# Head of a two-layer graph network on Trainium2: conv2's first two streams and first step split by batch, tile 0 as unit 3 of 0 to 4, a new order of loads and engine work, and low parts of streams placed one round later

## The chip, the cores and the metric

The kernel runs as one program on all 8 cores of one Trainium2 chip. Each core computes 2 of the 16 batches, with no exchange between cores. The metric is the device time in microseconds (us) of the slowest core. A core has five engines that each work through their own instruction list in order: PE (matmuls), DVE (vector operations), ACT (copies, scalings and functions), POOL (small work and accumulating DMAs) and SP (which issues loads and stores). They wait for each other through counting semaphores.

## The reference

`x` is (16, 1024, 256), one batch has 1024 nodes of 256 values. Layer 0 changes only the first 25 nodes of each batch. Layer 1 takes the result through a convolution branch, a message branch and a gated update. Cut to what matters:

```python
def layer0(x, adj):                       # on the first 25 nodes
    for g, idx in enumerate(GROUPS):      # five groups of nodes
        h = relu(norm(adj[idx]) @ (x[idx] @ W1[g]) + b1[g])
        fused[idx] += softmax(fusion_w)[g] * relu(norm(adj[idx]) @ (h @ W2[g]) + b2[g])
x = layernorm(x + layer0(x, adj))
h = relu(bn1(conv1(x)))                   # 1 tap
h = bn2(conv2(h))                         # 17 taps over the nodes, 256 to 256 channels
x_conv = relu(h + x)
x_nmp = (exp(-dist(x)) ) @ relu(x @ w_msg.T + b_msg)
out = layernorm(x + gated_update(x_conv, x_nmp, x))
```

## The kernel before

**Splitting.** Matmuls take each operand as a high part (the value cast to fp32r) and a low part (the value minus its high part). A product is three matmuls, high by high, high by low and low by high (`products`, L85). ACT makes most high parts by a cast, DVE the low parts by a subtraction, so each low part waits for its high part.

**Layer 0.** On PE the five groups go through `project(k)` (x W1), `transpose_adj`, `hidden(k)`, `support(k)` (h W2) and `group_out(k)`. They share four PSUM banks in the order of the list `FILLS` (L266): a step may write its bank when the step four places before has been read. ACT reads the banks (`read_sup1`, `relu_group`, `read_sup2`, `weight_out`), and DVE adds the weighted outputs into `fusedT` (`add_out`). `fuse` (L1044 in the trace) transposes the sum back with four transposes, and DVE adds it to tile 0 of x (L881).

**Layer norm, transposes and conv1, in units.** A core's x has 2 batches of 8 tiles of 128 nodes. `UNITS` and `PHASES` (L278 to 284) cut them into five units: 0 and 1 are tiles 4 to 7 of batch 0 and of batch 1, 2 and 3 are tiles 1 to 3 of each, 4 is tile 0 of both. Only tile 0 needs layer 0. A unit goes through `load_x` (SP), `norm` (DVE: statistics), `rstd_of` (POOL: a power and a product), `scale_x` (ACT), `transposes` (PE), `high_x` (ACT), `low_x` (DVE), `conv1` (PE, 12 matmuls) and `relu_h` (ACT), which writes `h`.

**conv2.** The 17 taps are arranged as a fast algorithm: 12 steps (`SUMS`), each with taps of its own and one of nine input streams, which are sums or differences of `h` (`Dt`). Step n on PE is `conv2(n)`, 36 matmuls of 512 columns (24 in step 9). It needs the taps' low part (`taps_low(n)`, DVE, behind `taps_high(n)`, ACT), the stream's low part, and the earlier results out of its bank (`sums(n - 2)`, DVE). Steps 0 and 1 use stream 0, step 2 stream 1, step 3 stream 2, steps 4 and 5 stream 3, then one new stream for each of steps 6, 7, 8 (8 and 9 share one), 10 and 11. Three slots hold streams, so a new stream is computed in round n of the table `STREAM_AT`, when the last step that used its slot is through: rounds 2, 3, 4, 6, 7 and 8 for streams 3 to 8.

The taps come as even and odd halves that are added first (`sum_pairs`; the sum for step 0 is L871, cast to its high part at L874). Streams 0 and 1 and step 0 are cut along the nodes: an early piece (columns 34 and up, all but tile 0) and a late piece (0 to 34). `first_difference`, `second_sum`, `high_early`, `low_early` and their late twins make the pieces. PE runs `conv2_early(0)` (18 matmuls of 444 columns), `conv1(4)`, `conv2_early(1)` (18 more) and `conv2_late` (36 matmuls of 68 columns).

**Order.** All orders are written out by hand, one list for each engine. On DVE round n of the loop (L913 to 933) is: `sums(n - 1)`, sometimes `add_up`, `taps_low(n + 1)`, then `stream` and directly behind it `low_d`, in rounds 5 and 9 `inner_difference`, in round 2 the low parts of three constants (`nodes_early`). On ACT round n is: `first_sums` (rounds 1 and 2: copies of steps 0 and 1 out of PSUM), in round 2 `high_d(2)`, `taps_high(n + 1)`, `high_d` of a new stream, in round 2 the constants' high parts, in rounds 4 and 5 two copies of `y`. `first_sums(1)` waits for the end of step 1.

```python
                        taps_low(n + 1)
                    if n in STREAM_AT:
                        stream(STREAM_AT[n])
                    if n in STREAM_AT:
                        low_d(STREAM_AT[n])
```

Behind conv2 come the message products, the exponentials and the gated update (`nodes_stage`), which the change doesn't touch.

Of the kernel before, what the change touches and what calls it, by code (L numbers as in the profile page):

```python
# [16 lines left out]
P = 128  # L17
NCORES = 8
NB, N, D = 16, 1024, 256
B = NB // NCORES  # L20
DC = D // P
# [67 lines left out]
def whole_program(nc, t):  # L89
# [5 lines left out]
    with ExitStack() as ctx:  # L95
# [7 lines left out]
        def region(size):  # L103
# [127 lines left out]
        gs0 = m.sem("first_pairs_summed")  # L231
        gs = m.sem("pairs_summed")
# [7 lines left out]
        de = m.sem("D_early_ready")  # L240
        deh = m.sem("D_early_hi_ready")
        del_ = m.sem("D_early_lo_ready")
        dla = m.sem("D_late_ready")
        dlah = m.sem("D_late_hi_ready")
        dlal = m.sem("D_late_lo_ready")
# [20 lines left out]
        FILLS = [(w[0], int(w[1])) for w in "U0 U1 U2 T0 U3 H0 U4 H1 S0 H2 H3 S1 H4 S2 S3 O0 S4 O1 O2 O3 O4 F0".split()]  # L266
        ACT_FILLS = [w for w in FILLS if w[0] in "UHS"]
        ACT_READS = [(w[0], int(w[1])) for w in "U0 U1 U2 U3 H0 U4 H1 H2 S0 S1 H3 H4 S2 S3 S4".split()]
# [3 lines left out]
        NE, EDGE = 2, (PAD + P) // 4  # L272
        EARLY, LATE = (EDGE, DW), (0, EDGE)
# [4 lines left out]
        PHASES = [((0,), range(4, 8)), ((1,), range(4, 8)), ((0,), range(1, 4)), ((1,), range(1, 4)), ((0, 1), range(0, 1))]  # L278
# [4 lines left out]
        UNITS = [((0,), range(4, 8), 4), ((1,), range(4, 8), 8), ((0,), range(1, 4), 11), ((1,), range(1, 4), 14),  # L283
                 ((0, 1), range(0, 1), 16)]
        NU = len(UNITS)
        X1_STORES = 16 * sum(len(u[0]) for u in UNITS)

# [39 lines left out]
        with nc.Block() as block:  # L327
            @block.sync
            def _(sp):
# [16 lines left out]
                load_w1(3)  # L346
                load_x(0)
                load_w1(4)
                sp.dma_start(w1stage[:], t["conv1_w"]).then_inc(cl, 16)
                sp.dma_start(bn[:], t["bn"]).then_inc(cl, 16)  # L350
                load_w2(0)
# [3 lines left out]
                load_x(2)  # L355
                load_x(3)
                load_w2(3)
                load_w2(4)
                load_x(4)
# [60 lines left out]
            def _(act):  # L420
                def taps_high(n):

                    src, inner = tap_source(n)
                    if n == 1:
                        act.wait_ge(gs, 1)
                        act.wait_ge(wh, 1)
# [66 lines left out]
                def high_early(k, i):  # L493

                    act.wait_ge(de, DC * k + (1 + i if k == 0 else DC))
                    ch, at = slice(2 * i, 2 * i + 2), slice(*EARLY)
                    nc.scalar.copy(Dhi[:, k, ch, :, at], Dt[:, k, ch, :, at]).then_inc(deh, 1)

                def high_late(k):

                    act.wait_ge(dla, k + 1)
                    at = slice(*LATE)
                    nc.scalar.copy(Dhi[:, k, :, :, at], Dt[:, k, :, :, at]).then_inc(dlah, 1)
# [33 lines left out]
                for k in range(4):  # L537
                    read_sup1(k)
                relu_group(0)
                read_sup1(4)  # L540
                scale_x(0)
                relu_group(1)
                relu_group(2)
                read_sup2(0)
                act.wait_ge(cl, 32)
                nc.scalar.copy(w1hi[:], w1stage[:]).then_inc(cw, 1)
                high_x(0)
                scale_x(1)
                act.wait_ge(wm, 1)
                nc.scalar.activation(wexp[:, :], fw, ACT.Exp, bias=wmax[:, :], accum_out=wsum[:, :]).then_inc(we, 1)  # L550
                high_x(1)
                read_sup2(1)
# [1424 lines left out]
```

## Time and profile before

| what | value |
|---|---|
| time, median of 3 runs | 373.09 us (366.51 to 373.1) |
| the profiled execution | 365.85 us |
| its span on the slowest core (core 5) | 364.1 us |
| spans of the eight cores | 360.6 to 364.1 us |
| PE, DVE, ACT, POOL busy | 329.7, 277.4, 153.8, 36.9 us |
| DMA moved, mean rate | 36.64 MB, 101 GB/s |

The profile is one execution of the program, shown on its slowest core. Times count from the start of its span. A timeline row gives the start, the length, the engine, the line, the operation and its operands, and in brackets how long the engine was idle before it and what ended that. A matmul's end is modelled, so rows of PE overlap a little, and PE's busy time is no measure of its load. The chain that ended last is followed back from the last instruction, at each piece to what released it.

### The profile page before, as it was taken

The numbers are of one execution on the slowest core, as the hardware profiler recorded it, in microseconds if no ns is written. First come the engines' busy times: TensorE is split into PE (matmuls) and PEld (weight loads), VectorE is DVE, ScalarE is ACT, GpSimd is POOL, SyncE is SP. The second block draws the span as 40 slices with busy tenths as digits, with TensorE's granted clock in tenths as the row PEclk, the third lists the DMA queues.
The fourth block names the chain that finished last, engine by engine and source line by source line (L and its number), as shares of the span: only waits on it lengthen the run. The fifth ranks groups of instructions, "written<-read, shape, count | busy, mean of one in ns | idle before, by whom it ended". The sixth has DMA issues, their size and how long they took to land.

```text
span 364.1 us, 4603 instructions; the slowest of 8 cores (360.6 to 364.1 us)
## 1 busy us (share of the span) xinstructions
PE 329.7 (91%) x1605; PEld 260.8 (72%) x1605; DVE 277.4 (76%) x525; ACT 153.8 (42%) x259; POOL 36.9 (10%) x61
## 2 busy tenths in 40 slices
PE   1999959999788989899979999998999989989992
PEld 0366859988666867568756876896888768768882
DVE  0536487969987988899899686877677787796875
ACT  0377865342338133572568336443323424312111
POOL 1132020000102001300000000000000000000442
PEclk9999997899999999999999999998999999999997
DMA  7999960000174806209577213003213312001110
GB/s 165 291 307 285 355 231 31 0 2 0 29 151 86 167 1 121 54 0 221 157 229 186 77 43 88 15 24 102 78 43 88 87 43 60 29 29 31 54 36 29
DMA packets 17572, 36.64 MB, mean 101 GB/s; under 512 B 2506, under 2 KB 8139, under 8 KB 17548
## 3 DMA queue, kind: packets, MB, share of 16 engines
q1 hardware_dynamic: 15816, 30.75, 28.5%
q0 software_dynamic: 1296, 5.51, 8.0%
q8 instruction: 13, 0.21, 0.2%
q10 hardware_dynamic: 436, 0.08, 0.1%
q14 instruction: 11, 0.09, 0.1%
HBM read 26.89 MB, written 4.19 MB: 85 GB/s over the span
## 4 chain that ended last, share of the span: by engine, by line
PE 52%; DVE 27%; issue 9%; ACT 7%; DMA 2%; POOL 1%; POOLq 0%; DVEq 0%; SPq 0%; ACTq 0%
PE f_pY L85 32%; PE f_pT L85 6%; PE f_pH L85 4%; DVE Alo L1624 3%; PE f_pY L1003 3%; DVE Dlo L727 3%; PE f_pY L1023 3%; ACT Dhi L511 2%; DVE wlo L755 2%; DMA w<-in_l_w 2%; ACT E L1481 2%; PE f_pY L1013 1%; DVE rz L1646 1%; DVE Dt L774 1%; PE f_pT L956 1%
## 5 line engine op out<-in xcount | busy, mean ns | idle before, releaser
L85 PE MATMUL f_pY<-Dhi,whi 128*128 128x512 f32 (+2 forms) x152 | 60.9, 401 | 5.6 <-DVE wlo L755 4.6
L85 PE MATMUL f_pY<-Dlo,whi 128*128 128x512 f32 (+2 forms) x152 | 59.8, 394 | 0.0
L85 PE MATMUL f_pY<-Dhi,wlo 128*128 128x512 f32 (+2 forms) x152 | 59.6, 392 | 0.0
L85 PEld LDWEIGHTS f_pY<-Dhi,whi 128*128 128x128 f32 x152 | 29.7, 195 | 13.6 <-DVE wlo L755 6.2
L1618 DVE TENSOR_TENSOR E<-E,adj 128x512 f32<-128x512 f32 x32 | 22.0, 688 | 21.1 <-ACT E L1481 21.1
L85 PEld LDWEIGHTS f_pY<-Dhi,wlo 128*128 128x128 f32 x152 | 29.7, 195 | 6.3
L85 PEld LDWEIGHTS f_pY<-Dlo,whi 128*128 128x128 f32 x152 | 29.7, 195 | 6.0 <-issue 0.2
L1517 ACT ACTIVATE th<-rz 128x512 f32<-128x512 f32 x16 | 10.1, 633 | 52.1 <-DVE rz L1646 52.1
L511 ACT CAST Dhi<-Dt 128x1036 fp32r<-128x1036 f32 x14 | 14.1, 1055 | 41.4 <-DVE Dt L777 14.3
L85 PE MATMUL f_pY<-Ahi,msgh 128*128 128x512 f32 x64 | 26.3, 411 | 4.8 <-DVE Alo L1624 4.8
L85 PE MATMUL f_pY<-Ahi,msgl 128*128 128x512 f32 x64 | 25.6, 400 | 0.0
L85 PE MATMUL f_pY<-Alo,msgh 128*128 128x512 f32 x64 | 25.3, 396 | 0.0
L727 DVE TENSOR_TENSOR Dlo<-Dt,Dhi 128x1036 fp32r<-128x1036 f32 x14 | 16.7, 1234 | 10.2 <-ACT Dhi L511 10.2
L1415 POOL TENSOR_TENSOR n_rstd<-n_veps,half 128x1 f32<-128x1 f32 x16 | 8.7, 544 | 149.7 <-DVE n_veps L1680 149.7
L1481 ACT ACTIVATE E<-f_pH 128x512 f32<-128x512 f32 x32 | 18.6, 592 | 11.8 <-PE f_pH L1785 11.7
L1524 ACT ACTIVATE nn<-n_arg 128x256 f32<-128x256 f32 x16 | 6.7, 418 | 39.8 <-DVE n_arg L1661 39.8
L1624 DVE TENSOR_TENSOR Alo<-E,Ahi 128x512 fp32r<-128x512 f32 x32 | 21.9, 683 | 0.0
L85 PE MATMUL f_pY<-whhh,xhi 128*128 128x512 f32 (+1 forms) x56 | 20.2, 360 | 1.9 <-DVE rz L1646 1.4
L1492 ACT CAST Ahi<-E 128x512 fp32r<-128x512 f32 x32 | 19.6, 613 | 1.4 <-DVE E L1618 1.4
L85 PE MATMUL f_pY<-wihh,chi 128*128 128x512 f32 (+1 forms) x52 | 18.0, 346 | 2.0 <-DVE ylo L1631 2.0
L85 PEld LDWEIGHTS f_pY<-Ahi,msgh 128*128 128x128 f32 x64 | 12.2, 191 | 10.2 <-DVE Alo L1624 8.2
L85 PE MATMUL f_pY<-whhh,xlo 128*128 128x512 f32 (+1 forms) x56 | 19.2, 343 | 0.0
(228 smaller groups left out, 802.3 us busy)
## 6 DMA issues: line engine op xcount, KB each, us to landing
adj<-in_adjT SPq DMA_DIRECT2D x32, 256.0 KB, 3.5
w<-in_l_w SPq DMA_DIRECT2D x10, 512.0 KB, 12.7
even<-in_conv_w SPq DMA_DIRECT2D x3, 768.0 KB, 20.3
odd<-in_conv_w SPq DMA_DIRECT2D x3, 768.0 KB, 22.6
y<-xlo POOLq DMA_DIRECT2D x4, 512.0 KB, 6.5
n_x<-x_scratch SPq DMA_DIRECT2D x16, 128.0 KB, 2.9
out<-outt SPq DMA_DIRECT2D x16, 128.0 KB, 1.9
even<-even POOLq DMA_DIRECT2D x2, 768.0 KB, 5.9
```

The lines of the kernel that those rows point to most:

```text
L85: last = nc.tensor.matmul(out, a, b, start=start and k == 0, stop=stop and k == len(steps) - 1)
L511: nc.scalar.copy(Dhi[:, a, ch, :, 0:DW], Dt[:, a, ch, :, 0:DW]).then_inc(dh, 1)
L727: nc.vector.tensor_tensor(Dlo[:, a, ch, :, 0:DW], Dt[:, a, ch, :, 0:DW], Dhi[:, a, ch, :, 0:DW].bitcast(F32), ALU.subtract).then_inc(dl, 1)
L755: nc.vector.tensor_tensor(wlo[:, n % 2], src, whi[:, n % 2].bitcast(F32), ALU.subtract).then_inc(wo, 1)
L1003: ins = nc.tensor.matmul(bank_of("U", k)[0:GR, :], x0T[:, c, :], w1[k][:, c, :], start=c == 0, stop=c == DC - 1)
L1023: ins = nc.tensor.matmul(bank_of("S", k)[0:GR, 0:D], hT[:, k, e, :], w2[k][:, e, :], start=e == 0, stop=e == HC - 1)
L1415: nc.gpsimd.tensor_tensor(rstd[:, :], veps[:, :], half[:, 0:1], ALU.pow).then_inc(g_p, 1)
L1481: nc.scalar.activation(E[:, n % 4], pD[n % 2][:, :], ACT.Exp).then_inc(e_r, 1)
L1492: nc.scalar.copy(Ahi[:, n % 3], E[:, n % 4]).then_inc(ah_r, 1)
L1517: nc.scalar.activation(th[:, :], rz[:, :], ACT.Tanh, scale=0.5).then_inc(th_r, 1)
L1618: nc.vector.tensor_tensor(E[:, n % 4], E[:, n % 4], adj[:, n % 4], ALU.mult).then_inc(a_r, 1)
L1624: nc.vector.tensor_tensor(Alo[:, a], E[:, n % 4], Ahi[:, a].bitcast(F32), ALU.subtract).then_inc(alo_r, 1)
```

## The change

Seven things change, all in the head and in the order of conv2's loop.

- **Units.** Tile 0 of both batches becomes unit 3, and tiles 1 to 3 of batch 1 become unit 4.
- **Split by batch.** Streams 0 and 1 and step 0 are cut by batch instead of by column. `difference_batch`, `sum_batch`, `high_batch` and `low_batch` work on one batch over all columns, and `conv2_batch(b)` is 36 matmuls of 256 columns. Batch 0 needs units 0 to 3, batch 1 also unit 4.
- **PE.** The group steps come first, each group's output as early as its support allows; `fuse` comes before all of conv1; the two halves of step 0 follow conv1.
- **Loads.** `small` (adjacency and masks) first, then w1_0, then `x0T`; w2_0 and the x units before w1_4; the taps in the order 2, 0, 1 instead of 0, 2, 1.
- **ACT and DVE** follow the new order. The sum of tap pair 0 and its cast come behind `norm(4)`; `sum_pairs(2)` and `sum_pairs(1)` come before the first difference.
- **`high_d(2)`** on ACT moves from round 2 to the end of round 1.
- **Low parts delayed.** `low_d` of a stream moves on DVE from directly behind its `stream` to the next round, behind `taps_low`.

```diff
-        PHASES = [((0,), range(4, 8)), ((1,), range(4, 8)), ((0,), range(1, 4)), ((1,), range(1, 4)), ((0, 1), range(0, 1))]
+        PHASES = [((0,), range(4, 8)), ((1,), range(4, 8)), ((0,), range(1, 4)), ((0, 1), range(0, 1)), ((1,), range(1, 4))]
...
+        BATCH_TO = [4, 5]
...
+                sp.dma_start(small[:], t["l0_small"]).then_inc(gl, 16)
+                load_w1(0)
                 sp.dma_start(x0T[:], t["l0_xT"]).then_inc(ld, 16)
-                load_w1(0)
-                sp.dma_start(small[:], t["l0_small"]).then_inc(gl, 16)
...
-                for i in (0, 2, 1):
+                for i in (2, 0, 1):
...
+                def high_batch(k, b):
+
+                    act.wait_ge(de[k], b + 1)
+                    ch = slice(b, None, B)
+                    nc.scalar.copy(Dhi[:, k, ch, :, 0:DW], Dt[:, k, ch, :, 0:DW]).then_inc(deh[k], 1)
...
                     if n == NS - 2:
                         hi_rows(0, 0)
-                    if n == 2:
-                        high_d(2)
                     if 1 <= n < NS - 1:
                         taps_high(n + 1)
+                    if n == 1:
+                        high_d(2)
...
+                def difference_batch(b):
+
+                    v.wait_ge(hr, DC * BATCH_TO[b])
+                    v.wait_ge(gm, PROJECTED)
+                    ch, S, lo, hi = slice(b, None, B), h4[:, :, 1::2, :], slice(0, DW), slice(1, DW + 1)
+                    nc.vector.tensor_tensor(Dt[:, 0, ch, :, lo], S[:, ch, :, lo], S[:, ch, :, hi],
+                                            ALU.subtract).then_inc(de[0], 1)
...
+                def low_batch(k, b):
+
+                    v.wait_ge(deh[k], b + 1)
+                    ch = slice(b, None, B)
+                    nc.vector.tensor_tensor(Dlo[:, k, ch, :, 0:DW], Dt[:, k, ch, :, 0:DW],
+                                            Dhi[:, k, ch, :, 0:DW].bitcast(F32), ALU.subtract).then_inc(del_[k], 1)
...
                 v.wait_ge(fadd, 1)
+                norm(3)
+                v.wait_ge(x_ld[4], 16)
                 norm(4)
+                low_x(2)
+                sum_pairs(0)
+                sum_pairs(2)
+                low_x(3)
+                v.wait_ge(gs[0], 1)
+                nc.vector.tensor_copy(whi[:, 0], tap_source(0)[0]).then_inc(wh, 1)
+                sum_pairs(1)
+                low_x(4)
                 v.wait_ge(pads, 2)
+                difference_batch(0)
                 taps_low(0)
+                low_batch(0, 0)
+                difference_batch(1)
+                sum_batch(0)
+                low_batch(0, 1)
+                sum_batch(1)
...
                         taps_low(n + 1)
+                    if n - 1 in STREAM_AT:
+                        low_d(STREAM_AT[n - 1])
                     if n in STREAM_AT:
                         stream(STREAM_AT[n])
-                    if n in STREAM_AT:
-                        low_d(STREAM_AT[n])
...
+                def conv2_batch(b):
+
+                    if b == 0:
+                        pe.wait_ge(wo, 1)
+                        pe.wait_ge(fadd, 1)
+                    pe.wait_ge(del_[0], b + 1)
+                    for co in range(DC):
+                        for ci in range(DC):
+                            ins = conv2_steps(0, ci, co, b)
+                        if b == B - 1:
+                            ins.then_inc(c2, 1)
...
+                transposes(2)
+                fuse(0)
                 conv1(0)
...
                 conv1(1)
                 transposes(3)
-                group_out(4)
                 conv1(2)
-                fuse(0)
+                transposes(4)
                 conv1(3)
-                transposes(4)
-                conv2_early(0)
                 conv1(4)
-                conv2_early(1)
-                conv2_late()
+                conv2_batch(0)
+                conv2_batch(1)
```

PE around `fuse` (the row that reads `fusedT`), before:

```order
L85 MATMUL f_pH<-xhi,w1hi 128x384
L85 MATMUL f_pH<-xlo,w1hi 128x384
L85 MATMUL f_pH<-xhi,w1lo 128x384
L1044 MATMUL f_pY<-ident,fusedT 128x128 x4
L85 MATMUL f_pH<-xhi,w1hi 128x384
```

and now:

```order
L992 MATMUL f_pY<-w_4_75,hT 64x256 x4
L1003 MATMUL f_pY<-nadjT,sup_86 128x64 x4
L925 MATMUL f_pT<-ident,x_65 128x128 x6
L1013 MATMUL f_pY<-ident,fusedT 128x128 x4
L85 MATMUL f_pH<-xhi,w1hi 128x512
L85 MATMUL f_pH<-xlo,w1hi 128x512
```

`fuse` stood behind conv1 of units 0 to 2 (here the last of unit 2, 384 columns) and stands now directly behind the group outputs (`sup`) and the transposes of unit 2, ahead of conv1 of unit 0.

ACT from the high part of tap 1 (`whi<-pairs`) on; `M` is a copy of a step's result out of PSUM, `Dhi<-Dt` the high part of a stream. Before:

```order
L435 ACTIVATE whi<-pairs 128x1536
L503 CAST Dhi<-Dt 128x8x34
L519 ACTIVATE M_63<-f_pY 128x512 x2
L435 ACTIVATE whi<-pairs 128x1536
L519 ACTIVATE M_63<-f_pY 128x512 x2
L511 CAST Dhi<-Dt 128x4x259 x2
L435 ACTIVATE whi<-pairs 128x1536
L511 CAST Dhi<-Dt 128x4x259 x2
```

and now:

```order
L431 ACTIVATE whi<-pairs 128x1536
L493 CAST Dhi<-Dt 128x2x2x259 x2
L509 ACTIVATE M_63<-f_pY 128x512 x2
L431 ACTIVATE whi<-pairs 128x1536
L501 CAST Dhi<-Dt 128x4x259 x2
L509 ACTIVATE M_63<-f_pY 128x512 x2
L431 ACTIVATE whi<-pairs 128x1536
L501 CAST Dhi<-Dt 128x4x259 x2
```

The high part of stream 2 (`Dhi`, 128x4x259 x2, the first of the two) stood behind both pairs of copies and stands now behind the high part of tap 2, ahead of the copies of step 1.

DVE in rounds 2 and 3 of the loop: `Dt<-Pt` is a stream, `Dlo` its low part, `wsel` and `wml` low parts of constants, `M` the sums of step 2, `wlo` the low part of tap 4. Before:

```order
L774 TENSOR_TENSOR Dt<-Pt 128x8x259
L727 TENSOR_TENSOR Dlo<-Dt,Dhi 128x4x259 x2
L1581 TENSOR_TENSOR wsel<-wse,wseh 128x24
L1581 TENSOR_TENSOR wml<-wmstg,wmh 128x256 x2
L816 TENSOR_TENSOR M_63<-M_63,f_pY 128x512 x4
L755 TENSOR_TENSOR wlo<-even,whi 128x1536
L776 TENSOR_TENSOR Dt<-Pt 128x4x259
```

and now:

```order
L751 TENSOR_TENSOR Dt<-Pt 128x8x259
L1544 TENSOR_TENSOR wsel<-wse,wseh 128x24
L1544 TENSOR_TENSOR wml<-wmstg,wmh 128x256 x2
L793 TENSOR_TENSOR M_63<-M_63,f_pY 128x512 x4
L732 TENSOR_TENSOR wlo<-even,whi 128x1536
L704 TENSOR_TENSOR Dlo<-Dt,Dhi 128x4x259 x2
L753 TENSOR_TENSOR Dt<-Pt 128x4x259
```

The low part of stream 3 stood directly behind the stream and stands now behind the low part of the tap, with the constants and the sums in between. Rounds 3, 4, 6, 7 and 8 change in the same way.

## Rows read from the trace of the kernel before

**Rows 1.** Chain that ended last, from the start: start us, us, what
```profile
7.94 7.26 PE f_pY L1003 x12
...
32.14 2.77 PE f_pH L85 x12
...
44.16 0.66 PE f_pT L956 x6
...
45.21 2.17 PE f_pH L85 x12
47.38 0.55 PE f_pY L1044 x4
...
50.06 1.48 POOL rstd L388
...
55.00 5.79 PE f_pY L85 x18
60.79 1.43 PE f_pH L85 x12
```

**Rows 2.** DVE's timeline: start us, us, engine line op out<-in xcount [idle before <-releaser]
```profile
8.99 0.48 DVE L837 TENSOR_TENSOR A<-small 64x320 f32<-64x320 f32 x1 [8.99 <-DMA small<-in_l_small]
...
29.70 1.07 DVE L631 BATCH_NORM_STATS2 stats<-x 128x6 f32<-128x256 f32 x3
...
42.62 1.02 DVE L660 TENSOR_TENSOR xlo<-f_pT,xhi 128x384 fp32r<-128x384 f32 x2 [0.30 <-ACT xhi L449]
43.56 0.95 DVE L874 CAST whi<-pairs 128x1536 fp32r<-128x1536 f32 x1
...
47.95 0.69 DVE L881 TENSOR_TENSOR x<-x,f_pY 128x512 f32<-128x512 f32 x1 [0.75 <-PE f_pY L1044]
...
81.46 2.39 DVE L727 TENSOR_TENSOR Dlo<-Dt,Dhi 128x1036 fp32r<-128x1036 f32 x2 [3.46 <-ACT Dhi L511]
83.80 1.76 DVE L752 SCALAR_TENSOR_TENSOR wlo<-pairs,whi 128x1536 fp32r<-128x1536 f32 x1
85.48 2.32 DVE L762 TENSOR_TENSOR Pt<-h 128x2080 f32<-128x2080 f32 x1
...
91.27 2.38 DVE L727 TENSOR_TENSOR Dlo<-Dt,Dhi 128x1036 fp32r<-128x1036 f32 x2 [1.13 <-ACT Dhi L511]
...
94.34 2.47 DVE L816 TENSOR_TENSOR M<-M,f_pY 128x512 f32<-128x512 f32 x4
```

**Rows 3.** DVE from 47.9 to 85.5 by line: busy, mean ns | idle before <-releasers
```profile
L755 DVE TENSOR_TENSOR wlo<-pairs,whi 128x1536 fp32r<-128x1536 f32 x2 | 3.5, 1754 | 0.2 <-ACT whi L435 0.2
...
L694 DVE TENSOR_TENSOR Dt<-h 128x900 f32<-128x900 f32 (+1 forms) x3 | 2.6, 873 | 1.9 <-ACT h L459 1.9
L727 DVE TENSOR_TENSOR Dlo<-Dt,Dhi 128x1036 fp32r<-128x1036 f32 x2 | 2.4, 1236 | 3.5 <-ACT Dhi L511 3.5
```

**Rows 4.** PE's timeline before two steps of conv2, and the chain's step 10
```profile
98.53 0.50 PE L85 MATMUL f_pY<-Dhi,whi 128*128 128x512 f32 x1 [1.88 <-DVE wlo L755]
...
118.00 0.50 PE L85 MATMUL f_pY<-Dhi,whi 128*128 128x512 f32 x1 [0.98 <-DVE wlo L752]
...
157.38 8.40 PE f_pY L85 x36
```

**Rows 5.** ACT's timeline in steps 3 and 5 of conv2
```profile
92.22 0.71 ACT L1441 CAST wmh<-wmstg 128x256 fp32r<-128x256 f32 x2
...
112.59 2.19 ACT L526 ACTIVATE y<-xhi,shift 128x1024 f32<-128x1024 f32 x2
```

**Rows 6.** SP's timeline and the DMA view: one load of the taps, us to landing
```profile
23.51 0.78 SPq L362 DMA_DIRECT2D odd<-in_conv_w  x1
...
odd<-in_conv_w SPq DMA_DIRECT2D x1, 768.0 KB, 20.8
```

**Rows 7.** Stretches: us, busy us of each engine (x), PEclk granted, DMA share, GB/s
```profile
54.00:60.00 6.00, 6.00 (x19) 5.49 (x20) 6.00 (x8) 3.38 (x5) 0.00 (x0) 0.53 0.14 46
...
70.00:74.00 4.00, 4.00 (x12) 3.10 (x12) 4.00 (x5) 1.98 (x2) 0.00 (x0) 0.59 0.00 0
```

More of the change, by code:

```diff
@@ L230, in whole_program @@
         pows = m.sem("bn_powered")
-        gs0 = m.sem("first_pairs_summed")
-        gs = m.sem("pairs_summed")
+        gs = [m.sem(f"pairs_summed{k}") for k in range(3)]
         outer_r = m.sem("outer_taps_summed")
@@ L239, in whole_program @@
         pr = m.sem("P_ready")
[L240 to L245, printed above, removed]
+        de = [m.sem(f"D_by_batch_ready{k}") for k in range(2)]
+        deh = [m.sem(f"D_by_batch_hi_ready{k}") for k in range(2)]
+        del_ = [m.sem(f"D_by_batch_lo_ready{k}") for k in range(2)]
         dr = m.sem("D_ready")
@@ L536, in _ @@
                 act.wait_ge(b1l, 32)
-                for k in range(4):
-                    read_sup1(k)
+                read_sup1(0)
+                read_sup1(1)
+                read_sup1(2)
                 relu_group(0)
-                read_sup1(4)
-                scale_x(0)
+                act.wait_ge(wm, 1)
+                nc.scalar.activation(wexp[:, :], fw, ACT.Exp, bias=wmax[:, :], accum_out=wsum[:, :]).then_inc(we, 1)
                 relu_group(1)
                 relu_group(2)
+                read_sup1(3)
@@ L544, in _ @@
                 read_sup2(0)
+                scale_x(0)
+                act.wait_ge(sm, 1)
+                weight_out(0)
+                read_sup2(1)
+                scale_x(1)
+                high_x(0)
+                relu_group(3)
                 act.wait_ge(cl, 32)
                 nc.scalar.copy(w1hi[:], w1stage[:]).then_inc(cw, 1)
[L547 to L550, printed above, removed]
+                read_sup1(4)
@@ L551, in _ @@
+                read_sup2(2)
+                weight_out(1)
                 high_x(1)
-                read_sup2(1)
-                relu_group(3)
                 relu_group(4)
+                weight_out(2)
+                read_sup2(3)
                 scale_x(2)
-                read_sup2(2)
-                read_sup2(3)
-                act.wait_ge(sm, 1)
-                weight_out(0)
+                read_sup2(4)
+                weight_out(3)
+                weight_out(4)
+                high_x(2)
@@ L576, in _ @@
-                for i in range(DC):
-                    high_early(1, i)
+                high_batch(0, 0)
                 relu_h(4)
-                high_late(0)
+                high_batch(0, 1)
                 taps_high(1)
-                high_late(1)
+                high_batch(1, 0)
+                high_batch(1, 1)
                 for n in range(NS):
@@ L672, in sum_pairs @@
                     v.wait_ge(wl[i], 32)
-                    v.wait_ge(gm, len(ACT_FILLS))
-                    nc.vector.tensor_tensor(taps(1, i), taps(0, i), taps(2, i), ALU.add).then_inc(gs, 1)
+                    if i:
+                        v.wait_ge(gm, len(ACT_FILLS))
+                    nc.vector.tensor_tensor(taps(1, i), taps(0, i), taps(2, i), ALU.add).then_inc(gs[i], 1)
                 def outer_taps(a):
```

196 lines of the change are left out of this document (61 added, 135 removed).

## The prediction, made before the changed kernel ran

> **What bounds the kernel now.** I read the granted-clock view first, then the page's slices, then the chain of waits from the start, then the DVE and ACT timelines beside it. The reader is to see three stretches.
>
> From 7.94 to 47.93 the chain lies on PE alone [rows 1]: PE starts when the first group weights land and goes from the small group products to the first convolution and its transposes without a wait. The chain then leaves PE. The four transposes of `fuse` start at 47.38. Behind them come DVE's addition into tile 0, the statistics, POOL's power (1.48 from 50.06), ACT's scaling and the last transposes.
>
> From 47.95 to 85.48 DVE works almost without a gap. Its timeline starts with the addition [rows 2] and its idle time in the stretch is 1.9 + 0.2 + 3.5 = 5.6 [rows 3]. So what releases the second convolution is DVE's string behind `fuse`, and the 3.5 is a wait for ACT. There ACT had the high parts of stream 2 queued behind copies that need step 1 of conv2 to be finished.
>
> From there to about 150 DVE hands out one step after the other. PE waited 1.88 before step 4 and 0.98 before step 6 [rows 4]. DVE itself waits for ACT's high part at each stream, 1.13 at 91.27 [rows 2].
>
> The execution that was profiled took 365.85, with a span of 364.1, so 1.75 lies around the span. I sum against it. It stands beside the lowest of the runs shown (366.51); the median, 373.09, is 7.24 above it, and the same saving on that median is the upper end of my range.
>
> **The change part by part.**
>
> *`fuse` ahead of conv1.* In the chain, conv1 of units 0, 1 and 2 and the transposes of unit 3 stand ahead of `fuse`; now they stand behind it. That takes 2.77 + 2.77 (unit 1 has the same form) + 2.17 + 0.66 = 8.37 from its start [rows 1]. The new load order puts `small` and w1_0 ahead of x0T, 752 KB before PE's first product. As the third load `small` let DVE start at 8.99 [rows 2], where PE starts now at 7.94, so I add 1.05. The bounds are 0 (the two small loads run beside the large one) and 1.05; I take the late one, being the same bytes. `fuse` starts at 47.38 - 8.37 + 1.05 = 40.06. DVE's addition follows 0.57 later, as it does now: 40.63 where it was 47.95.
>
> That needs the group steps to be free of new waits in their new order. The tightest places by the durations are the last two `weight_out` and additions, which end within 0.2 of the fuse. I price nothing there; if that cover fails, DVE's string slips one for one.
>
> *DVE's string from the addition to the low part of tap 3.* It took 85.48 - 47.95 = 37.53. Take off the idle 5.6: the relu of the last unit comes earlier, and ACT's high part of stream 2 no longer stands behind the copies of step 1. Put on what used to lie ahead of `fuse`: the statistics of three tiles (1.07 [rows 2] and about 0.5 of small operations, an estimate: 1.6), two low parts of 384 columns (1.02 each), one sum of taps (1,536 columns, as the 1.76 at 83.80), and the cast of the taps (0.95). That is 6.3. The split by batch replaces pieces by edge of the same total elements; I price it at nothing, with bounds of 0.5 either way. The string becomes 37.53 - 5.6 + 6.3 = 38.2.
>
> One new wait is in it. `difference_batch(0)` needs the relu of unit 3, and ACT reaches that only after two scalings that wait for POOL. With two powers at 1.48 each and a product behind each [rows 1], my count of ACT's work puts it 0.2 to 0.5 after DVE is ready (an estimate); I take 0.5. The low part of tap 3 then ends at 40.63 + 38.2 + 0.5 = 79.3 in place of 85.48: 6.2 earlier.
>
> *Step 0 of conv2 on PE.* Now it starts at 55.00, with the first 18 of its matmuls in 5.79 [rows 1]. It will start later, when the low part of batch 0 is there: by the string some 16.6 after the addition, about 57.3. But it is shorter: 72 matmuls of 256 columns at 1.43/12 = 0.12, 8.6 in all. Then steps 1 to 3 at 8.40 [rows 4] end at 57.3 + 8.6 + 25.2 = 91.1. DVE has step 4 ready only at 92.4 (below), so PE stays hidden with 1.3 to spare.
>
> *Low parts delayed.* In each round DVE did stream, wait, low part, sums, tap; now sums, tap, low part, stream.
>
> Round 3: the stream ends at 91.27 - 1.13 = 90.14 now [rows 2], so at 84.0. DVE's next work is the two low constants, and their casts stand on ACT behind the high parts: 92.22 + 0.71 - 90.14 = 2.8 after the stream [rows 5]. With 0.35 for the constants, 2.4 for the sums [rows 2], 1.7 for the tap and 1.2 for the first half of the low part, step 4 starts at 92.4, 6.1 earlier. Nothing is won there: a wait of 2.8 takes the place of the 1.13. The second half and the stream follow, so stream 4 ends at about 95.9. Now it directly follows the tap that releases step 4 at 98.53, and takes 2.3: 100.8. So 4.9 earlier, 1.3 of the 6.2 given back.
>
> Round 4: ACT needs 2.0 for the high parts and 1.5 for the tap, DVE's sums cover 2.4, and 1.1 of waiting stays, as before.
>
> Round 5: the tap stands on ACT behind the high parts and two copies of y (2.19 [rows 5]); that chain is unchanged, so step 6 starts 4.9 earlier, at 113.1. But the low part, which filled this wait, now stands behind it: 2.34 later from there (81.46 to 83.80 [rows 2]), 2.55 earlier in all.
>
> Rounds 7 and 8: sums and `add_up` cover ACT's 3.5, so 1.13 is won in each, 4.8 at stream 8. From there ACT's chain to step 10 (157.38 [rows 4]) is as before. In the last rounds DVE has one more low part behind a tap, for which I take off 0.3.
>
> The sum: 6.2 - 1.3 - 2.35 + 2 x 1.13 - 0.3 = 4.5. All behind step 11 hangs on it and moves along. 365.85 - 4.5 = 361.3.
>
> *Loads.* The taps that start the string are now loaded third and fourth of six. The fourth was issued at 23.51 and landed 20.8 later [rows 6], at 44.3; DVE wants it about 4.4 after the addition, at 45.0. So 0.7 covers it, and each microsecond later costs one.
>
> **The rivals.**
>
> *The clock falls in the new gaps.* PE now has short gaps between 46 and 57, while it waits for ACT and DVE. In the stretch 54 to 60, behind an idle PE, the granted clock was 0.53, and 0.59 from 70 to 74, behind a run of matmuls of 68 columns [rows 7]; 0.50 is the 1.2 GHz level. If the first batch of step 0 runs there, its 36 matmuls lose what the 18 lost at 55.00: 5.79 against 18 x 0.205 (an estimate from 0.12 for 256 columns) = 3.7, so 2.1. PE has 1.3 to spare, yet ACT's copy of step 1 also releases tap 3. I price 1.7: 363.0. For it: the gaps, about 2 before step 0. Against it: none is as long as the one at 50.
>
> The Trainium skill (TensorE: Matmul & The Clock Gate, Part 1) puts it as "the default state is throttled, and activity releases the throttle". [rows 7] agree: both falls follow stretches with little for PE. By that rule the missing 68-column run would also spare the second fall, and a fall in the new gaps would give the 363.0 of this case.
>
> *The head's gain is kept and the second fall goes with it.* If ACT's casts and copies are not in the way in rounds 3 and 5, 6.2 stays, and the steps at 70 to 74 no longer run at 1.2 GHz on the slowest core, worth up to 1.4 more: 358.2. Against it stands the order on ACT, which the change leaves as it is there.
>
> *Late loads.* If the fourth tap load or the second group weights land 2.5 later in the new order, the string slips by it: 363.8.
>
> *The other side: the low part behind the tap costs its whole length in every round.* Place: the six rounds in which a low part stands behind the low tap on DVE. Price: 2.34 a round, as I count for round 5; six of them are 14, less the head's 6.2: 7.8 slower, 373.7. It decides from the point where ACT's tap comes on average 1.0 a round later than DVE's former order would have had it (6.2/6). For it: ACT has the tap behind the high parts in each round. Against it: only in round 5 are two copies between.
>
> *It doesn't do what it says.* Splitting by batch does not start conv2 earlier: step 0 starts about 2 later. That is in the forecast already.
>
> **How the numbers follow.** Forecast (361.3, its own range 359 to 362.8) 0.46; gain kept (358.2) 0.20; clock (363.0) 0.18; late loads (363.8) 0.10; other side 0.06. About 2%, 7.3, is what a measurement of this kernel tells from no change. The second case alone lies around and beyond it: faster 0.20, slower 0.06, the rest 0.74. The range goes from 357.0 (the second case, less 1.2 for the open 1.05 of the first load) to 368.6 (the saving on the median of the runs shown, 373.09 - 4.5), which takes in the clock and the loads.
>
> **What would show it.** Right: the `fuse` transposes near 40 and DVE's addition near 40.6; DVE without a gap of over 1 from there to 79; the wait for ACT's stream 2 gone; step 4 near 92.4, step 6 near 113; a DVE wait of over 4 before the low tap of step 6, and one of nearly 3 before the low constants. Wrong: a PE wait ahead of `fuse`; the tap sum waiting for its load; a granted clock of 0.5 around 57 to 62; step 4 starting right behind step 3, which would make PE the bound.

## The result, and the profile after

| what | before | changed |
|---|---|---|
| median (runs) | 369.8 us (4) | 361.95 us (4, 360.34 to 362.44) |
| profiled execution | 365.85 us | 360.34 us |
| its span, slowest core | 364.1 us (core 5) | 358.5 us (core 7) |
| spans of the eight cores | 360.6 to 364.1 us | 355.3 to 358.5 us |

The ratio is 0.9864, with a 95% interval of 0.9826 to 0.9902: 5.0 us faster, less than the 2% bound. The forecast was 361.3.

The chain that ended last, core 7 of the changed kernel, answers to [rows 1] (start us, us, what):

```profile
8.75 6.11 PE f_pY L972 x8
...
15.25 1.86 PE f_pY L972 x4
17.11 2.82 PE f_pY L982 x24
19.93 2.95 PE f_pY L972 x4
...
42.66 5.51 PE f_pH L85 x24
...
57.46 0.71 DVE Dlo L695
...
113.99 25.88 PE f_pY L85 x99
```

L972 is a group projection, four matmuls each. The first eight take 6.11 where the four at 15.25 take 1.86. The second group's weights are not the reason: their load, issued at 2.42, took 8.1 to land, and the fifth matmul starts only at 12.22 (weight loads of PE, PEld; the DMA view and the timeline):

```profile
w<-in_l_w SPq DMA_DIRECT2D x1, 512.0 KB, 8.1
...
12.22 0.23 PEld L972 LDWEIGHTS f_pY<-w,x0T 128*64 128x64 f32 x1 [0.62 <-issue]
13.07 0.23 PEld L972 LDWEIGHTS f_pY<-w,x0T 128*64 128x64 f32 x1 [0.62 <-issue]
```

The eight start 0.76 to 0.91 apart, only the last one 0.43 behind the one before it, and the four at 15.25 again about 0.43 apart. So PE begins at half the rate, and the kernel before begins in the same way. The granted clock of this stretch reads 1.00, so its rows don't show why.

L982 is a `hidden` step. The four matmuls behind the 24 of L982 take 2.95. From 113.99 to 139.87 the chain lies on PE, not on DVE.

DVE's timeline answers to [rows 2]:

```profile
42.70 0.69 DVE L850 TENSOR_TENSOR x<-x,f_pY 128x512 f32<-128x512 f32 x1 [0.75 <-PE f_pY L1013]
...
78.58 1.75 DVE L729 SCALAR_TENSOR_TENSOR wlo<-pairs,whi 128x1536 fp32r<-128x1536 f32 x1
80.25 2.31 DVE L739 TENSOR_TENSOR Pt<-h 128x2080 f32<-128x2080 f32 x1
...
87.10 0.18 DVE L1544 TENSOR_TENSOR wsel<-wse,wseh 128x24 fp32r<-128x24 f32 x1 [2.19 <-ACT wseh L1404]
...
100.29 1.76 DVE L732 TENSOR_TENSOR wlo<-even,whi 128x1536 fp32r<-128x1536 f32 x1 [1.08 <-ACT whi L431]
...
112.18 1.76 DVE L729 SCALAR_TENSOR_TENSOR wlo<-even,whi 128x1536 fp32r<-128x1536 f32 x1 [4.35 <-ACT whi L431]
```

Between 42.70 and 80.25 no row has a wait: the 1.9 and 3.5 of [rows 3] are gone. The two waits forecast for rounds 3 and 5 are there, 2.19 and 4.35. PE's timeline answers to [rows 4]; the last row but one is the first matmul of step 6:

```profile
54.83 0.41 PE L85 MATMUL f_pH<-xhi,w1hi 128*128 128x384 f32 x1 [1.47 <-DVE xlo L650]
...
58.84 0.35 PE L85 MATMUL f_pY<-Dhi,whi 128*128 128x256 f32 x1 [1.68 <-DVE Dlo L695]
...
93.52 0.47 PE L85 MATMUL f_pY<-Dhi,whi 128*128 128x512 f32 x1 [0.65 <-DVE Dlo L704]
...
113.99 0.79 PE L85 MATMUL f_pY<-Dhi,whi 128*128 128x512 f32 x1 [3.28 <-DVE wlo L729]
114.58 0.63 PE L85 MATMUL f_pY<-Dlo,whi 128*128 128x512 f32 x1
```

The granted clock, in stretches with the columns of [rows 7]:

```profile
20.00:24.00 4.00, 4.00 (x8) 1.39 (x8) 1.75 (x12) 1.60 (x6) 1.22 (x2) 0.57 1.00 395
54.00:60.00 6.00, 3.49 (x22) 3.23 (x23) 6.00 (x7) 2.32 (x4) 0.00 (x0) 1.00 0.01 3
70.00:74.00 4.00, 4.00 (x19) 3.24 (x18) 4.00 (x4) 2.43 (x2) 0.00 (x0) 1.00 0.01 4
112.00:120.00 8.00, 6.01 (x15) 4.75 (x16) 7.40 (x7) 3.71 (x4) 1.74 (x2) 0.57 1.06 199
```

Both falls of [rows 7] are gone, on all eight cores. Two others have come: at 20 to 24 (cores 1, 6 and 7) and at 112 to 120 behind the wait of 3.28 (seven of eight cores).

The 5.6 by which the span is shorter split at two marks, which every core has: DVE's addition behind `fuse`, and the first product of the message stage. On core 5 before they stand at 47.95 and 181.39, on core 7 now at 42.70 and 177.25. So the addition comes 5.25 earlier, the stretch from there to the message stage is 1.11 longer (133.44 to 134.55), and the rest is 1.46 shorter (182.71 to 181.25). The last part is a late clock fall, in the message stage: all eight cores have it in the execution before (247 to 254), and cores 0 and 4 alone in this one (243 to 247). There the rest takes 182.7 and 182.9, on the other six 181.1 to 181.2.

The middle stretch is the finest measure that these traces give. In the changed kernel it is 134.55 to 134.59 on every core; in the kernel before it is 130.7 to 130.9 on four cores and 132.4 to 133.6 on the four that have the second fall (66 to 74). The experiments are read by it:

| kernel | addition to message stage, us | ratio to before (95%) |
|---|---|---|
| before | 130.68 to 133.57 | 1 |
| changed | 134.55 to 134.59 | 0.9864 (0.9826 to 0.9902) |
| changed, control | 134.54 to 134.62 | 0.985 (0.9815 to 0.9885) |
| low parts behind their streams | 133.47 to 133.51 | 0.9845 (0.9822 to 0.9868) |
| before, low parts delayed | 131.84 to 135.10 | 0.9978 (0.9962 to 0.9995) |
| `fuse` behind two units | 134.54 to 136.21 | 1.0007 (0.9989 to 1.0026) |
| step 0 whole | 138.94 to 140.04 | 1.001 (0.9988 to 1.0032) |
| filler before step 6 | 134.55 to 134.62 | 0.9857 (0.9805 to 0.9909) |
| tap 6 cast early | 130.12 to 130.16 | 0.9737 (0.9714 to 0.976) |
| the same, low parts direct | 134.26 to 134.61 | 0.9882 (0.9848 to 0.9917) |
| hidden steps apart | 134.58 to 134.60 | 0.9867 (0.9839 to 0.9894) |
| before, edge mixed | 131.06 to 132.52 | 0.9935 (0.9911 to 0.9959) |
| x0T first | 134.56 to 134.89 | 0.9923 (0.9894 to 0.9953) |
| three edits of order | 128.02 to 128.07 | 0.9697 (0.9658 to 0.9737) |

All ratios leave out runs in which some cores were held at a lower clock (among the four before, the two at 373.1), and as cores 6 and 7 were so held in the profiled execution of "hidden steps apart" (0.81 from 14 to 177), its numbers here and below are those of the other six.

### The profile page after: what moved, and what is told of

It is laid out like the page before. It is cut to its first block, busy times and chain, and to the rows that moved or that the text cites. A ratio compares the mean times of both kernels' runs of the same rounds, so it can differ in the third digit from the quotient of the medians.

```text
span 358.5 us, 4597 instructions; the slowest of 8 cores (355.3 to 358.5 us)
## 1 busy us (share of the span) xinstructions
PE 325.8 (91%) x1605; PEld 256.9 (72%) x1605; DVE 276.6 (77%) x522; ACT 153.0 (43%) x257; POOL 36.7 (10%) x61
## 4 chain that ended last, share of the span: by engine, by line
PE 53%; DVE 26%; issue 9%; ACT 8%; DMA 2%; POOL 1%; SPq 0%; POOLq 0%; DVEq 0%; ACTq 0%
PE f_pY L85 33%; PE f_pT L85 6%; PE f_pY L972 4%; PE f_pH L85 3%; DVE Alo L1587 3%; PE f_pY L992 3%; DVE Dlo L704 2%; DMA x0T<-in_l_xT 2%; ACT E L1444 2%; ACT Dhi L501 2%; DVE wlo L729 1%; DVE rz L1609 1%; PE f_pY L982 1%; ACT whi L431 1%; DVE Dt L757 1%
## 5 line engine op out<-in xcount | busy, mean ns | idle before, releaser
L85 PE MATMUL f_pY<-Dhi,whi 128*128 128x512 f32 (+1 forms) x152 | 59.2, 390 | 5.6 <-DVE wlo L729 3.3
L85 PE MATMUL f_pY<-Dlo,whi 128*128 128x512 f32 (+1 forms) x152 | 58.3, 384 | 0.0
L85 PE MATMUL f_pY<-Dhi,wlo 128*128 128x512 f32 (+1 forms) x152 | 58.2, 383 | 0.0
L972 PE MATMUL f_pY<-w,x0T 128*64 128x512 f32 x20 | 13.0, 796 | 8.7 <-DMA x0T<-in_l_xT 8.7
```

What stands on the lines that cost most here:

```text
L85: last = nc.tensor.matmul(out, a, b, start=start and k == 0, stop=stop and k == len(steps) - 1)
L972: ins = nc.tensor.matmul(bank_of("U", k)[0:GR, :], x0T[:, c, :], w1[k][:, c, :], start=c == 0, stop=c == DC - 1)
```

## The experiments

**What the parts of the change are worth.** First the head: `fuse` put back behind two units of the first convolution.

```diff
                 transposes(2)
-                fuse(0)
                 conv1(0)
                 conv1(1)
+                fuse(0)
```

> The changed kernel with fuse on PE behind the first convolution's units 0 and 1, all else as changed. Theory A (all of the head's gain hangs on when fuse starts, one for one): fuse 5.5 later (2 x 2.77, near 45 to 47.5), DVE's addition, step 0 and every later step 5.5 later, 5.0 to 6.0 us slower than the changed kernel, so no faster than the kernel before. Rival B (PE's 3.3 before step 6 takes up most of it): 0 to 2.5 slower. Rival C: PE's longer wait behind fuse lets the clock fall as well: 7 to 8 slower.

Ratio 1.0007, as slow as the kernel before; against the 0.985 of the control (the changed kernel, run again beside this one) that is 1.6%, 5.8 us. The middle stretch stays 134.54 to 134.61 on five cores, so there all of it comes from the start of `fuse`. On the other three it is 135.9 to 136.2: PE's gap behind `fuse` brings clock falls at 46 to 60 on every core, and there one at 62 to 70 too. Theory A, with a trace of C on three cores.

Then step 0 as one step behind both batches, with the second wait on the low parts:

```diff
-                conv2_batch(0)
-                conv2_batch(1)
...
-                for n in range(1, NS):
+                for n in range(NS):
```

> The changed kernel with step 0 of the second convolution as one step of 36 matmuls of 512 columns behind the low parts of both batches, in place of 72 of 256. Theory A (PE would be late): step 0 from about 62.3 to 70.7 where it was 58.84 to 67.5; step 1's end, for which the cast of tap 3 waits, is 2.6 to 3.2 later, and so the low part of tap 3 and steps 4 and 6: 2.4 to 3.0 us slower than the changed kernel, up to 5.5 if the gap of 5 on PE before step 0 lets the clock fall. Rival B (PE is hidden behind DVE): within 1.0 of the changed kernel.

1.001 to the control's 0.985 is 5.9 us, past A's upper end of 5.5; the stretch is 4.4 to 5.5 longer, and six of the eight cores have the late fall as well. PE's row before the step, and the clock behind it, on core 1:

```profile
62.26 0.77 PE L85 MATMUL f_pY<-Dhi,whi 128*128 128x512 f32 x1 [5.17 <-DVE Dlo L695]
```

```profile
62.00:68.00 6.00, 5.74 (x14) 4.52 (x15) 6.00 (x7) 2.23 (x3) 0.00 (x0) 0.50 0.01 3
```

So the step is both late and run at half clock. The split by batch keeps PE's gaps at 1.47 and 1.68, and with those no core's clock fell.

Third, the low parts, in the changed kernel and in the kernel before:

```diff
-                    if n - 1 in STREAM_AT:
-                        low_d(STREAM_AT[n - 1])
                     if n in STREAM_AT:
                         stream(STREAM_AT[n])
+                    if n in STREAM_AT:
+                        low_d(STREAM_AT[n])
```

> The changed kernel with each low part of a stream again directly behind its stream on DVE; the rest as changed. Theory A (the time comes from the head alone, and the delay of the low parts gives some of it back: a wait for the constants' casts in round 3 and a low part behind the late tap in round 5): every step from 4 on stands 5.2 earlier than in the kernel before, so step 4 near 93.3, a wait of about 1.1 on PE before step 5, step 6 near 112.9 (113.99 in the changed kernel, slowest core), the first products of the message stage 1.0 earlier; 1.0 us faster than the changed kernel. Rival B (the delay is worth its hidden wait of 1.13 in each of six rounds): 3 to 6 us slower than the changed kernel.

The stretch is 1.07 shorter, as A said, with PE waits of 0.45, 1.21, 0.99 and 1.52 before steps 4, 5, 6 and 8. The ratio, 0.9845, lies between the control's 0.985 and what A asks for (0.982), and can't tell them apart; six of its eight cores had the late clock fall at 242 to 252 in the profiled execution, which adds 1.5, and two of the changed kernel's. B is out.

> The kernel before with only the delay of the low parts in the loop. Theory A: a wait of nearly 3 before the low constants, a wait of over 4 before the low tap of step 6, and the hidden waits of 1.13 in rounds 7 and 8 make it 1 us slower than the kernel before (0 to 2 slower). Rival B (the delay alone is worth 1.13 in each of six rounds): 3 to 6 us faster than the kernel before.

The waits of 2.19 and 4.35 are there in this kernel too. On the two cores without a second fall the stretch grows from 130.7 to 131.9, 1.1 as expected. But the time came out 0.2% shorter (0.8 us), against A's sign. One of its eight cores had the late fall, in the kernel before all eight; the rest behind the message mark takes 181.1 to 181.4 on seven cores against 182.65 to 182.83. The stretch bears A out, the time does not, and why the late fall came less often is open.

**The wait in round 5.** ACT casts tap 6 before the high part of stream 5 and the copies of `y`:

```diff
-                    if 1 <= n < NS - 1:
+                    if 1 <= n < NS - 1 and n != 5:
                         taps_high(n + 1)
                     if n == 1:
                         high_d(2)
+                    if n == 4:
+                        taps_high(6)
```

> The changed kernel with ACT's cast of step 6's taps moved ahead of the high part of stream 5 and the copies of y. Theory A (the order on ACT in round 5 costs PE its wait of 3.28 before step 6): DVE's wait of 4.35 before the low tap falls under 0.5, step 6 starts right behind step 5 near 110.8 in place of 113.99, steps 7 and 8 follow, and 2.0 to 3.3 of it is there at the end: 2 to 3.3 us faster than the changed kernel. Rival B (the waits before steps 9 and 10 hang on ACT's and DVE's own strings, which this does not shorten): PE's gain is given back there, within 0.7 of the changed kernel. Rival C (the sum of these taps by POOL's DMAs is not there before 104.7 and holds up ACT): the stream's high part is late, no gain or up to 1 slower.

0.9737 to the control's 0.985: 4.1 us faster, and the stretch is 4.43 shorter, more than A's 3.3. DVE's row has no wait now (core 5):

```profile
107.11 1.75 DVE L731 SCALAR_TENSOR_TENSOR wlo<-even,whi 128x1536 fp32r<-128x1536 f32 x1
```

What came back is DVE's wait of 4.35, not PE's of 3.28; the clock fall at 110 to 120 went as well. Which of the two counted was tried with matmuls that only fill PE's wait:

```diff
+                    if n == 6:
+                        for _f in range(14):
+                            nc.tensor.matmul(pT[0][:, :], xhi[:, 0, 0, 0:P], xhi[:, 0, 0, 0:4 * P], start=True, stop=True)
                     pe.wait_ge(wo, n + 1)
```

> The changed kernel with 14 matmuls of 512 columns added on PE between steps 5 and 6, whose results nobody reads; they stand in the wait of 3.3 and take nothing away from it. Theory A (PE's wait lets the clock fall, and the fall makes step 6 about 2.5 longer; but DVE's string, late by its own wait of 4.35, is the bound right behind): the clock stays 1.00 at 110 to 120 on every core, step 6 takes 8.4 in place of 10.9, and the time is 0.3 to 1.2 us shorter than the changed kernel. Rival B (the fall is the larger part of what round 5 costs): 2 to 3 us shorter. Rival C (the fall does not hang on the wait): the clock falls again, no gain.

PE's timeline on core 3, the filler and the next two marks:

```profile
111.14 3.35 PE L1050 MATMUL f_pT<-xhi 128*128 128x512 f32 x14
114.58 0.50 PE L85 MATMUL f_pY<-Dhi,whi 128*128 128x512 f32 x1
114.92 0.39 PE L85 MATMUL f_pY<-Dlo,whi 128*128 128x512 f32 x1
...
133.20 0.47 PE L85 MATMUL f_pY<-Dhi,whi 128*128 128x512 f32 x1 [1.55 <-DVE Dlo L704]
```

```profile
112.00:120.00 8.00, 7.91 (x34) 6.14 (x34) 6.92 (x6) 4.24 (x4) 2.28 (x3) 1.00 1.07 201
```

The fall is gone on every core: it hung on the wait. And nothing is won, not even A's 0.3: the stretch is 134.57 again. A wait of 1.55 for DVE's low part stands before step 8 instead. The fall of step 6 cost nothing, since DVE, 4.35 late, was the bound behind it.

> The changed kernel, unaltered, as a control beside the runs of this group, for the spread of its clock falls over cores. Theory A: the granted clock falls behind PE's wait of 3.3 before step 6 on every core (110 to 120), in the head (18 to 24) on some cores, and on no core at 46 to 74; ratio to the kernel before 0.983 to 0.990. Rival B: the fall at 110 to 120 is a chance of one execution and is missing on several cores.

The head's falls are on five cores here, and the one behind the wait on six of eight (seven of eight in the first execution), so "on every core" was too much. The gaps of 1.5 and 1.7 at 53 to 59 brought none on sixteen cores.

With the early cast, the low parts directly behind their streams once more:

> The changed kernel with step 6's tap cast early on ACT, and with the low parts directly behind their streams as before. Theory A (the delay of the low parts pays only once the late cast is out of the way: without the delay DVE's waits of 1.13 for ACT stand in the open in rounds 3 to 8): steps 4, 5 and 6 each behind a PE wait of about 1, step 6 1.3 later than with the delay; 1.5 to 4 slower than the early cast with the delay (356.7), so 358.2 to 360.7. Rival B (PE has the slack, the delay is worth nothing either way, as in the pair without the early cast): within 1.0 of 356.7.

5.3 us slower than with the delay by the ratios (0.9882 to 0.9737), 4.3 by the stretch, more than A's 4. DVE's wait for stream 5's high part is not 1.13 but more, and ACT's timeline (core 1) shows why:

```profile
108.37 2.39 DVE L706 TENSOR_TENSOR Dlo<-Dt,Dhi 128x1036 fp32r<-128x1036 f32 x2 [2.77 <-ACT Dhi L501]
```

```profile
105.91 1.49 ACT L431 ACTIVATE whi<-even 128x1536 fp32r<-128x1536 f32 x1 [6.74 <-DMA even<-even]
107.30 2.00 ACT L501 CAST Dhi<-Dt 128x1036 fp32r<-128x1036 f32 x2
```

The early cast waits for POOL's sum of these taps and holds up the high part behind it, which is rival C of the earlier run, in this order only. PE waits 0.45, 1.20, 1.69 and 1.51 before steps 4, 5, 6 and 8 on this core, where the delayed order waits 0.67 and 0.64 before 4 and 8. So the delay costs 1.1 in the changed kernel and is worth 4.3 when the cast is out of the way.

**The clock and narrow matmuls.** The three `hidden` steps of 8 matmuls of 64 columns were set apart on PE (`FILLS`, ACT's reads likewise):

```diff
-U0 U1 T0 U2 H0 H1 H2 U3 S0 S1 O0 S2 H3 U4 O1 H4 O2 S3 S4 O3 O4 F0
+U0 U1 T0 U2 H0 U3 H1 S0 H2 S1 O0 S2 H3 U4 O1 H4 O2 S3 S4 O3 O4 F0
```

> The changed kernel with the three steps of 8 matmuls of 64 columns, which stand side by side on PE (24 matmuls), set apart by a group projection and a support step. Theory A (the fall of the granted clock at 20 to 24 on cores 1, 6 and 7 of the changed kernel comes from that run of narrow matmuls): the granted clock is 1.00 there on every core, the fuse transposes of the slowest core come 1.7 earlier (near 40.3), and the slowest span is that of a core without the fall, 357.2: 1.3 us faster than the changed kernel. Rival B (the fall follows the wait for the second group weights near 11 to 13): cores with a clock near 0.55 at 20 to 24 again, within 0.5 of the changed kernel.

On the six cores the granted clock does not fall from 8 to 48, where it fell on three and on five of eight cores in the two executions of the changed kernel; the slowest of the six starts its addition at 41.23, against 42.70 and 43.37. But the time is the same (0.9867): four of the six have the late fall (the rest takes 182.6 to 183.4). The cause of the head's fall is shown; a gain in time is not.

And in the kernel before, the 68-column matmuls of step 0 no longer in one run:

```diff
-                conv2_late()
+                late_with_first()
...
+                    for i in range(9):
+                        put(first[2 * i])
+                        put(late[9 + 3 * i])
+                        put(first[2 * i + 1])
+                        put(late[10 + 3 * i])
+                        put(late[11 + 3 * i])
```

> The kernel before with the 36 matmuls of 68 columns of step 0 no longer in one run: 9 stand alone, 27 are put between the first 18 matmuls of step 1 (no more than two narrow ones in a row), nothing else moved. Theory A (the second fall of the clock in the kernel before, at 66 to 76 on four of eight cores, comes from that run of narrow matmuls): the clock is 1.00 from 64 to 80 on every core, the fall at 52 to 60 behind PE's idle 3.9 stays, the slowest core's message products start 1.0 to 2.5 earlier (181.4 in the kernel before): 0.5 to 2.5 us faster than the kernel before. Rival B (the fall still hangs on the gap at 50, or on step 1 itself): falls at 66 to 76 on several cores again, the time the same.

Core 5 of it, which answers to the second row of [rows 7]:

```profile
54.00:60.00 6.00, 3.88 (x14) 3.56 (x15) 6.00 (x8) 3.27 (x7) 0.94 (x1) 0.72 0.18 61
66.00:70.00 4.00, 3.77 (x26) 3.40 (x25) 3.83 (x5) 0.74 (x2) 0.00 (x0) 1.00 0.00 0
70.00:74.00 4.00, 4.00 (x27) 3.55 (x27) 4.00 (x4) 0.60 (x1) 0.00 (x0) 1.00 0.00 0
```

No core has a fall there; the first fall is on all eight. So the run of narrow matmuls made the second fall. The ratio is 0.9935 (0.9911 to 0.9959), 2.4 us faster. How much of that is the second fall stays open: the longest stretch is only 1.05 shorter (133.57 to 132.52), and the late fall is on five cores here, on eight before. The message products of the slowest core start at 181.49, no earlier than 181.39 before, as its addition comes at 50.19 here.

**Loads.**

```diff
-                sp.dma_start(small[:], t["l0_small"]).then_inc(gl, 16)
-                load_w1(0)
                 sp.dma_start(x0T[:], t["l0_xT"]).then_inc(ld, 16)
+                load_w1(0)
+                sp.dma_start(small[:], t["l0_small"]).then_inc(gl, 16)
```

> The changed kernel with its first three loads in the order of before (x0T, the first group's weights, small). Theory A (the second group's weights decide when the second projection runs, not the first load): PE's first matmul up to 1 earlier, the end of the second projection and fuse where they were (fuse behind the first matmul by 0.5 to 1 more), within 1.0 of the changed kernel. Rival B (as the forecast priced it, the first load moves everything one for one): fuse 1.05 earlier, 1 us faster.

PE's first matmul comes at 7.29 in the mean of the cores (8.13 and 8.80 in the two executions of the changed kernel), DVE's addition at 40.8 (40.8 and 42.2). Against the one that is nothing, against the other 1.4, so the pair doesn't decide. The time was 0.7% longer than the control's, mostly through one to three cores of a run with a mean clock of 0.97 to 0.98 and a span of 361 to 364; the profiled execution (361.34) has no such core. Open. Theory A's reason can be read directly: in both executions of the changed kernel the second group's weights had landed 0.97 to 2.63 before the fifth matmul started, on every core, so nothing waited for them; with x0T first they came just in time (0.04 and 0.15 before it) on cores 2, 5 and 7.

The order of the other loads and the move of `high_d(2)` were not run by themselves.

**A version that beats both.** The early cast, the hidden steps apart, and on ACT the constants' casts ahead of stream 3's high part:

```diff
+                    if n == 2:
+                        nodes_early()
                     if n in STREAM_AT:
                         high_d(STREAM_AT[n])
-                    if n == 2:
-                        nodes_early()
```

> The changed kernel with three edits of order: step 6's tap cast early on ACT (as in the run that was 4.7 faster), the constants' casts on ACT ahead of the high part of stream 3, and the three hidden steps on PE set apart. Theory A (what is left in rounds 3 to 5 and in the head are the wait of 2.2 on DVE before the constants, PE's waits of 0.65 before steps 4 and 8, and the clock fall at 18 to 24): clock 1.00 in the head on every core, DVE's wait before the constants under 0.5, PE's two waits gone, 1 to 2.5 us faster than the version with the tap cast alone (356.7), so 354.2 to 355.7. Rival B (PE is the bound from step 0 on, and the slowest core's falls later in the program decide): within 0.7 of 356.7.

The median is 356.29 (353.96 to 357.98), the ratio 0.9697 (0.9658 to 0.9737): 3.0% faster than before. The stretch is 2.1 shorter than with the early cast alone, on every core, as A asked. DVE's row before the constants has no wait left (core 2):

```profile
83.28 0.18 DVE L1546 TENSOR_TENSOR wsel<-wse,wseh 128x24 fp32r<-128x24 f32 x1
```

Less than that arrives in the time: the intervals of this version and of the early cast alone overlap. In the profiled execution one core decides, whose span is 356.1 beside 348.4 to 352.6: core 0, where PE's first matmul came at 10.04 and the clock fell at 36 to 42.

## Why the prediction was right, and which of its steps missed

The time (361.95) lies 0.7 from the forecast and inside its range. Some steps missed, and they offset each other.

*`fuse` at 40.06: missed by 2.0 on the slowest core.* It started at 42.01, with a PE wait of 0.22 for the last of DVE's additions. On cores 0 and 3 to 5 it stands at 38.9 to 39.2. The first load was priced well (8.75, forecast 8.99). Two things were not in the sum. One is the clock fall behind the 24 narrow matmuls, 1.7 (1.09 on the four behind them, and 0.64 on the sixteen after, which take 4.26 on core 7 and 3.62 on core 0). The other is the start at half rate: the first eight matmuls take 5.9 on core 7, where they took 5.4 on core 5 of the kernel before. By core they take 4.8 to 6.3 in the changed kernel and 5.1 to 6.4 in the kernel before, so the new order is not shown to matter in it. The prediction priced "nothing there" for the group steps in their new order; it looked at who waits for whom, not at the widths that stand together.

*DVE's string of 38.2, and 0.5 for the relu: 1.1 too long.* From the addition to the end of tap 3's low part it took 37.55 (42.70 to 80.25), with no wait for the relu. The idle 5.6 went as forecast. Yet about half of it was clock. Cores 0, 1, 6 and 7 of the kernel before, which have no second fall, wait 1.56 less in the row that [rows 2] show for core 5 (DVE's timeline, core 7):

```profile
79.94 2.39 DVE L727 TENSOR_TENSOR Dlo<-Dt,Dhi 128x1036 fp32r<-128x1036 f32 x2 [1.90 <-ACT Dhi L511]
```

On core 0 of the run "before, low parts delayed", where the second fall lasts twice as long, the same row waits 5.05. The wait for the relu, 1.85 on core 5, is 0.56 to 0.80 on those four cores, whose first fall is half as long. On core 7 the string took 34.8 (49.16 to 84.0), so against such a core the change makes it 2.8 longer.

*Step 0 at 57.3 to 65.9, and PE hidden till step 4: right.* It ran from 58.84, 16.1 behind the addition (forecast 16.6), and PE still waited 0.65 before step 4 at 93.52.

*The low parts: right, to a few tenths.* DVE's streams 4, 6, 7 and 8 ended at 100.8, 127.65, 138.8 and 150.0 and end at 96.7, 125.9, 135.8 and 145.8. So round 3 gave back 1.1 of 5.2 (forecast 1.3), round 5 then 2.3 (2.34), and rounds 7 and 8 won 1.2 each (1.13); the 0.3 at the end was nothing. In all the rounds cost 1.0 where 1.7 was forecast. The undone delay shows the same 1.07. Step 6 at 113.99 (113.1), the wait of 4.35 ("over 4") and that of 2.19 (2.8) stand where they were said to.

*Not in the sum:* the late fall, 1.46 of the 5.6, which came in all cores of the profiled execution before and in two after.

So: 5.25 measured where 7.3 was forecast, 1.11 given back where 2.8 was, and 1.46 that nobody forecast. That the number came so close is in part luck.

*The rivals.* The clock did not fall in the new gaps of 46 to 57 on any core, but it fell in a gap of 3.28 at 110, where the prediction had not looked, and there it cost nothing. The Trainium skill (TensorE: Matmul & The Clock Gate, Part 1) has it that "the default state is throttled, and activity releases the throttle"; the step as a whole (gap of 5.17, then 0.50) and the filler (1.00) agree. "The gain is kept" (358.2) needed ACT's order to be changed, and the early cast alone, with 356.7, did that. The other side, a whole low part lost in every round, failed in rounds 7 and 8. Late loads did not come: the second group's weights lay 1.6 to 2.2 ahead of their use on every core, and the taps' loads, which the prediction thought tight, made nobody wait.

## What to carry to other kernels

Read a wait on the engine that is the bound behind it: DVE's 4.35 came back whole, while PE's 3.28 and the half clock of step 6, which looked worse, cost nothing. Before the slowest core's row is put into a sum, read the same row on its neighbours; a part of it may be a clock fall that they don't have. When steps are put in a new order, look at which narrow matmuls come to stand side by side, and at what an early cast then waits for: the same cast made the stretch 4.4 shorter in one order and 0.8 to 1.1 longer in the other. And a row that takes too long need not hide a wait: the eight matmuls of 6.11 ran slowly, and their weights had long landed.

## What the hardware showed that was not expected

PE need not stand idle for its clock to fall. Behind 36 matmuls of 68 columns it fell on four of eight cores, and behind 24 of 64 columns on three and on five of eight, with PE busy all through in its rows; with the same matmuls spread out, on none of eight and of six, and at 18 to 24 on none of eight in the version with three edits. In the kernel before the narrow ones also cost as much as wide ones: 36 of 68 columns take from 65.75 to 69.69, 0.11 each, where those of 256 columns take 0.12 (58.84, 59.03, 59.15 and on, at full clock).

A wait of 3.28 let it fall on 13 of 16 cores, waits of 1.47 and 1.68 on none of 16. One fall in the message stage adds 1.5 to a core's time and comes on none to all of the eight cores, by kernel and also by execution (two cores and none in the two of the changed kernel). What decides that is open; it is as large as the differences that most of these runs were made for, and the stretch between two marks on one core shows them where the time of the slowest core does not.
